# The first attention stage: work begun per half of a batch, q and k stacked on every seventh partition, score tiles in a ring of three banks

### What is the reference?

```python
q = heads(x @ wq + bq)                    # B, 16 heads, S, 16
k = heads(x @ wk + bk)
v = heads(x @ wv + bv)
scores = jnp.einsum('bhqd,bhkd->bhqk', q, k) / jnp.sqrt(jnp.float32(hd))
rel = pos[None, :] - pos[:, None]
scores = scores + (slopes[:, None, None] * rel + causal)[None]
attn = jax.nn.softmax(scores, axis=-1)
out = jnp.einsum('bhqk,bhkd->bhqd', attn, v)
return out.transpose(0, 2, 1, 3).reshape(B, S, D) @ wo + bo
# then: layer norm; top-1 mixture of 8 experts and a shared one; layer norm;
# gated linear attention; layer norm; attention and a second mixture of experts; layer norm
```

### Which lines change?

- The projections run in the order batch, half of the features, q or k. ScalarE takes the high part from PSUM with the bias added, VectorE the rest from PSUM; there is no float32 copy of q and k any more, and the factor 0.25 moves into the exponential's scale.
- Each 128-feature half of a batch is stored, and stacked in five sets (heads 0 to 3, 4 to 7, 8 to 15 of batch 0; two sets of 8 heads of batch 1). Batch 1 is projected between tiles of the first pass.
- A slot's 16 rows lie on every seventh partition (slot s on s, s+7, s+14, ...), 112 partitions in all; the seventh slot holds bias and maxima, which are split in two parts and no longer three.
- q stacks are loaded on SyncE's queue, k stacks, bias rows and maxima on GpSimd's. The loads of wo, x and bo follow the stacks, the add of bo to x is GpSimd's.
- The first pass has 88 fills in place of 128 tiles: up to four heads share a PSUM bank, one mask matmul and one reduction. Fills, turned maxima and turned outputs share a ring of banks 5, 6 and 7. 17 fills come ahead of the second pass, 19 in the first group's units and 11 in each later group's.
- ScalarE copies the output of a group, which VectorE did. Experts 0 to 4 are loaded between the stores of maxima.

```diff
-        QK6 = [cut(21504 + 8192 * w, 8192, BF16) for w in range(2)]
+        QK_PARTS = cut(0, 3 * B * QT * S // 2, BF16).rearrange("p (n x t) -> p n x t", n=B * QT, x=3)
+        QK_REST = cut(6144, 2 * S).rearrange("p (i t) -> p i t", i=2)
+        QK_STACK = [cut(21504 + 8192 * n, 8192, BF16).rearrange("p (h t) -> p h t", h=H) for n in range(2)]
+        STACK_ROWS = [[t[s:ROWS:SLOTS7, :, :] for s in range(SLOTS7)] for t in QK_STACK]
+        MAX_HL = cut(42496, 2 * P, BF16)[0:4 * QT, :].rearrange("p (i a n) -> p i a n", i=2, a=2)
...
-        max_rest = cut(42496, P)[0:4 * QT, :]
...
-        Q_SLOT = [0, 0, 1, 1, 0, 2]
-        K_SLOT = [0, 1, 0, 1, 2, 0]
+        SLOT_PARTS = [[0, 0, 1, 1, 0, 2], [0, 1, 0, 1, 2, 0]]
+        BIAS_SLOT = 6
+        MAX_ROWS = slice(SLOTS7 * 4 + BIAS_SLOT, ROWS, SLOTS7 * 8)
+        STACKED = [(0, 0, 4), (0, 4, 4), (1, 0, 8), (2, 0, 8), (3, 0, 8)]
+        STACK_OF = [0, 1, 2, 2, 3, 3, 4, 4]
+        PROJ = [(c, j, w) for c in range(B) for j in range(2) for w in range(2)]
+        PROJ_BANK = [0, 1, 2, 3, 1, 2, 3, 4]
+        V_BANK = [4, 0, 0, 1]
+
+
+        FILLS = [(0, (0, 1, 2, 3)), (1, (0, 1)), (1, (2, 3)), (2, (0,)), (2, (1,)), (2, (2,)), (2, (3,)),
+                 (3, (0,)), (3, (1,)), (3, (2,)), (3, (3,))]
+        N_FILLS = len(FILLS)
+        FIRST_FILLS = 17
+        UNITS_A = [(G, j) for G in range(GROUPS) for j in range(QT)]
+        STEP_FILLS = [[5, 5, 5, 4]] + [[3, 3, 3, 2]] * (GROUPS - 1)
...
+        def stack_slot(n, w, s):
+
+            quarter, first, heads = STACKED[n]
+            c, h = quarter // 2, quarter % 2 * 8 + first
+            return (STACK_ROWS[w][s][:, h:h + heads, c * S:(c + 1) * S],
+                    scratch[w, SLOT_PARTS[w][s], HD0 * h:HD0 * (h + heads), c * S:(c + 1) * S]
+                    .rearrange("(h d) t -> d h t", d=HD0))
...
-            for c in range(B):
-                for w, src in ((0, io["q_bias_rows"]), (1, io["k_bias_rows"])):
-                    dst = QK6[w].rearrange("p (h t) -> p h t", h=H)[96:P, :, c * S:(c + 1) * S]
-                    sp.dma_start(dst, src.rearrange("h r t -> r h t")).then_inc(sem("bias_rows_in"), 16)
-            for n in range(8):
-                c, w, j = n // 4, n // 2 % 2, n % 2
-                sp.wait_ge(sem("split_done"), n + 1)
-                sp.dma_start(scratch[w, :, j * P:(j + 1) * P, c * S:(c + 1) * S].rearrange("q p t -> p q t"),
-                             parts[:, n]).then_inc(sem("parts_stored"), 16)
-                if n % 4 == 3:
-
-                    sp.wait_ge(sem("parts_stored"), 64 * (c + 1))
-                    for w2, slots in ((0, Q_SLOT), (1, K_SLOT)):
-                        for s, part in enumerate(slots):
-                            dst = QK6[w2].rearrange("p (h t) -> p h t", h=H)[16 * s:16 * s + 16, :, c * S:(c + 1) * S]
-                            sp.dma_start(dst, scratch[w2, part, :, c * S:(c + 1) * S]
-                                         .rearrange("(h d) t -> d h t", d=HD0)).then_inc(sem(f"stacked{c}"), 16)
-
-            for k in range(GROUPS):
-                b, g = k // 4, k % 4
-                sp.wait_ge(sem("max_part3"), k + 1)
-                sp.dma_start(max_rows[k].rearrange("q x n -> x q n"), max_parts[:, k % 2])\
-                    .then_inc(sem("maxima_stored"), 16)
-                sp.wait_ge(sem("maxima_stored"), 16 * (k + 1))
-                sp.dma_start(QK6[0].rearrange("p (h t) -> p h t", h=H)[108:111, 4 * g:4 * g + 4, b * S:(b + 1) * S],
-                             max_rows[k].rearrange("q (h i) n -> q h (i n)", h=4))\
-                    .then_inc(sem(f"max_rows_in{k % 2}"), 16)
+            for w, name in enumerate(("L0_attn_wq", "L0_attn_wk")):
+                sp.dma_start(W_A[w], io[name].rearrange("(k p) n -> p k n", p=P)).then_inc(sem("w_qk0"), 16)
+
+            def store_parts(n):
+
+                c, j, w = PROJ[n]
+                wait(sp, sem(f"parts_stored{w}"), 16 * (n // 2))
+                sp.wait_ge(sem("a_parts"), n + 1)
+                sp.dma_start(scratch[w, :, j * P:(j + 1) * P, c * S:(c + 1) * S].rearrange("x p t -> p x t"),
+                             QK_PARTS[:, n, :, :]).then_inc(sem(f"parts_stored{w}"), 16)
+
+            def stack_q(n):
+
+                quarter, first, heads = STACKED[n]
+                sp.wait_ge(sem("parts_stored0"), 16 * (quarter + 1))
+                wait(sp, sem(f"stacked_q{n % 2}"), 96 * (n // 2))
+                for s in range(BIAS_SLOT):
+                    sp.dma_start(*stack_slot(n, 0, s)).then_inc(sem(f"stacked_q{n % 2}"), 16)
+
+            def store_maxima(k):
+                sp.wait_ge(sem("a_taken"), TAKEN["maxima", k])
+                wait(sp, sem(f"maxima_stored{k % 2}"), 16 * (k // 2))
+                sp.dma_start(max_rows[k].rearrange("a q n -> q a n"), MAX_HL[:, k % 2, :, :])\
+                    .then_inc(sem(f"maxima_stored{k % 2}"), 16)
+
+            def load_experts(slots):
...
+            store_parts(0)
+            store_parts(1)
+            stack_q(0)
+            stack_q(1)
+            store_parts(2)
+            store_parts(3)
+            stack_q(2)
+            store_maxima(0)
+            for n in (4, 5):
+                store_parts(n)
+            stack_q(3)
+            for n in (6, 7):
+                store_parts(n)
+            stack_q(4)
+            sp.dma_start(W_A[3], io["L0_attn_wo"].rearrange("(k p) n -> p k n", p=P)).then_inc(sem("w_o0"), 16)
+            sp.dma_start(X[:, :, :], io["x"].rearrange("(t p) n -> p t n", p=P)).then_inc(sem("x_in"), 16)
+            sp.dma_start(biasrow[:, 1, :], io["L0_attn_bo"].rearrange("(o n) -> o n", o=1).to_broadcast([P, D]))                .then_inc(sem("x_in"), 16)
+            store_maxima(1)
+            store_maxima(2)
+            for w in range(2):
+                sp.wait_ge(sem(f"parts_stored{w}"), 64)
+            for k in range(3, GROUPS):
+                load_experts((k - 3,))
+                store_maxima(k)
...
+
+                pool.wait_ge(sem("parts_stored1"), 16 * (STACKED[n][0] + 1))
+                wait(pool, sem(f"stacked_k{n % 2}"), 96 * (n // 2))
+                for s in range(BIAS_SLOT):
+                    pool.dma_start(*stack_slot(n, 1, s)).then_inc(sem(f"stacked_k{n % 2}"), 16)
+
+            def load_maxima(k):
+                b, g = k // 4, k % 4
+                pool.wait_ge(sem(f"maxima_stored{k % 2}"), 16 * (k // 2 + 1))
+                pool.dma_start(QK_STACK[0][MAX_ROWS, 4 * g:4 * g + 4, b * S:(b + 1) * S],
+                               max_rows[k].rearrange("a (h i) n -> a h (i n)", i=QT))\
+                    .then_inc(sem(f"max_rows_in{k % 2}"), 16)
...
-            pool.wait_ge(sem("stacked1"), 192)
+            stack_k(0)
+            stack_k(1)
+            stack_k(2)
+            load_bias_rows(1)
+            load_maxima(0)
+            stack_k(3)
+            stack_k(4)
+            load_maxima(1)
+            load_maxima(2)
+            pool.wait_ge(sem("x_in"), 32)
+            nc.gpsimd.tensor_tensor(X[:, :, :], X[:, :, :], biasrow[:, 1, :].unsqueeze(1).to_broadcast([P, TT, D]),
+                                    ALU.add).then_inc(sem("x_plus_bo"), 1)
+            for k in range(3, GROUPS):
+                load_maxima(k)
...
+            def fill(k):
+
+                b, g, i, heads = heads_of(k)
+                w, bank, n = (i + 1) * P, ring_bank(("fill", k)), len(heads)
+                if k % N_FILLS == 0:
+                    n_loads = STACK_OF[4 * b + g]
+                    pe.wait_ge(sem(f"stacked_q{n_loads % 2}"), 96 * (n_loads // 2 + 1))
+                    pe.wait_ge(sem(f"stacked_k{n_loads % 2}"), 96 * (n_loads // 2 + 1))
+                    pe.wait_ge(sem(f"bias_rows_in{b}"), 32)
+                ring_free(("fill", k))
+
+                for at in range(n):
+                    h = 4 * g + heads[at]
+                    nc.tensor.matmul(PS[:, bank, at * w:(at + 1) * w], stacked(0, b, h, i * P, w), stacked(1, b, h, 0, w),
+                                     start=at == 0, stop=False, skip_group_check=True)
+                by_head = PS[:, bank, 0:n * w].rearrange("p (h k) -> p h k", h=n)
+                ins = nc.tensor.matmul(by_head[:, :, i * P:w], identb[:, :],
+                                       maskb[:, :].unsqueeze(1).to_broadcast([P, n, P]), start=False, stop=True,
+                                       skip_group_check=True)
+                ins.then_inc(sem("a_filled"), 1)
+                if k % N_FILLS == 0 and k > 0:
+                    turn_maxima(k // N_FILLS - 1)
+                if k == GROUPS * N_FILLS - 1:
+                    turn_maxima(GROUPS - 1)
...
+            pe.wait_ge(sem("warm_set"), 1)
+            keep_warm(7, 14)
+            for n in range(4):
+                project(n)
+            project_v(0)
+            project_v(1)
             pe.wait_ge(sem("consts_in"), 64)
-            pe.wait_ge(sem("bias_rows_in"), 64)
-            pe.wait_ge(sem("stacked0"), 192)
```

(229 more changed lines are left out.)

205 lines of the change are left out of this document (54 added, 151 removed).

### Where does the old version spend its time?

The page is one execution under the profiler, slowest core; times in us unless marked ns, Lnnn a source line. Parts: engine busy times, 40 slices in busy tenths (PEclk is TensorE's granted clock), DMA queues, the critical chain, the costliest instruction groups (busy, mean ns, idle before and its releaser), DMA issues. The chain is left out here.

```text
span 1112.1 us, 15726 instructions
## 1 busy us (share of the span) xinstructions
PE 983.0 (88%) x5489; PEld 714.4 (64%) x5502; DVE 639.5 (58%) x1379; ACT 402.4 (36%) x850; POOL 290.8 (26%) x352
## 2 busy tenths in 40 slices
PE   9066888999994988888999999999999789999995
PEld 4023445566662344456888888888888668888884
DVE  5164764422224346686777777777777646544445
ACT  4003454222120622234555555554555432222222
POOL 1000000200005065423434344333440304433420
PEclk9557999999997999998999999999999999999998
DMA  9993009501113200001121111211101105334321
GB/s 261 123 146 89 4 4 359 198 19 34 47 34 116 75 1 1 29 1 38 39 77 39 39 39 39 77 39 39 39 10 39 58 19 162 107 109 124 100 71 38
DMA packets 44474, 80.06 MB, mean 72 GB/s; under 512 B 5280, under 2 KB 30096, under 8 KB 44400
## 3 DMA queue, kind: packets, MB, share of 16 engines
q1 hardware_dynamic: 40544, 73.03, 23.8%
q0 software_dynamic: 1264, 4.06, 1.1%
q10 hardware_dynamic: 2592, 2.00, 0.8%
HBM read 69.74 MB, written 9.34 MB: 71 GB/s over the span
## 5 line engine op out<-in xcount | busy, mean ns | idle before, releaser
L1564 POOL CAST WP_high<-A 128x256 fp32r<-128x256 f32 x128 | 52.9, 413 | 239.6 <-DVE rinv L1350 233.3
L1250 ACT ACTIVATE A<-PS,negmax 128x128 f32<-128x128 f32 (+3 forms) x128 | 67.6, 528 | 130.3 <-DVE negmax L1344 130.3
L1566 POOL TENSOR_TENSOR WP_low<-A,WP_high 128x256 fp32r<-128x256 f32 x128 | 98.7, 771 | 10.2
L1998 DVE TENSOR_REDUCE negmax<-PS 128x1 f32<-128x128 f32 (+3 forms) x128 | 58.8, 485 | 61.3 <-PE PS L1798 61.2
L1455 ACT ACTIVATE A<-PS 128x512 f32<-128x512 f32 x50 | 29.8, 598 | 141.5 <-PE PS L1495 141.5
L1495 PE MATMUL PS<-XT_high,W_high 128*128 128x512 f32 x200 | 78.6, 393 | 0.5 <-DVE XT_low L1197 0.5
L1637 DVE TENSOR_TENSOR A<-PS,A 128x512 f32<-128x512 f32 x44 | 30.4, 691 | 83.8 <-PE PS L1495 80.0
L1495 PE MATMUL PS<-XT_high,W_low 128*128 128x512 f32 x200 | 78.2, 391 | 0.0
L1495 PE MATMUL PS<-XT_low,W_high 128*128 128x512 f32 x200 | 78.1, 391 | 0.0
L1353 DVE TENSOR_SCALAR A<-A,rinv 128x128 f32<-128x128 f32 (+3 forms) x128 | 74.8, 584 | 4.5
L1796 PE MATMUL PS<-A 128*128 128x256 bf16 (+3 forms) x117 | 37.5, 338 | 35.9 <-DMA A<-qk_parts 28.0
(11 more groups left out here) (282 smaller groups left out, 2614.8 us busy)
## 6 DMA issues: line engine op xcount, KB each, us to landing
A<-in_w_qkv SPq DMA_DIRECT2D x16, 768.0 KB, 4.5
A<-in_w_chunks SPq DMA_DIRECT2D x25, 384.0 KB, 3.4
A<-in_L_w_gate_up SPq DMA_DIRECT2D x8, 1024.0 KB, 13.2
A<-qk_parts SPq DMA_DIRECT2D x24, 256.0 KB, 14.6
A<-in_L_w_down SPq DMA_DIRECT2D x8, 512.0 KB, 12.2
A<-in_w_o SPq DMA_DIRECT2D x16, 256.0 KB, 2.7
A<-cw_rows SPq DMA_DIRECT2D x8, 512.0 KB, 4.0
qk_parts<-A SPq DMA_DIRECT2D x8, 384.0 KB, 11.5
```

What stands on the lines that cost most here:

```text
L1250: nc.scalar.activation(PB1[:, N % 4, 0:w], PS[:, N % 2, 0:w], ACT.Exp, bias=negmax[:, N % 8:N % 8 + 1], accum_out=rowsum[:, N % 8:N % 8 + ...
L1564: nc.gpsimd.tensor_copy(WP[m % 2][0][:, half], raw).then_inc(sem("d_w_high"), 1)
L1566: nc.gpsimd.tensor_tensor(WP[m % 2][1][:, half], raw, WP[m % 2][0][:, half].bitcast(F32), ALU.subtract)\
L1998: nc.vector.tensor_reduce(negmax0[:, b, bass.ds(QT * h + i, 1)], PS[:, 6 + i % 2, 0:(i + 1) * P], AX_X, ALU.max, negate=True).then_inc(sem ...
```

### How long did it take before?

| what | value |
|---|---|
| median of three runs | 1119.19 us |
| the profiled execution | 1113.86 us |
| its span in the profile | 1112.1 us |
| TensorE matmuls busy | 983.0 us, 88% |
| VectorE busy | 639.5 us, 58% |
| ScalarE busy | 402.4 us, 36% |
| GpSimd busy | 290.8 us, 26% |

### What was expected?

Transfers were taken to bound the kernel first, TensorE afterwards. A 40 us earlier second pass, less 3, plus 3, less 4, gave about 36 us and 1083 us; range 1066 to 1100 in 8 cases of 10.

### Did it help?

New time over old: 0.9664, so faster.

The changed kernel takes 1078.31 us, the median of four runs (1077.06 to 1080.23), where the kernel before took 1118.37 in its own four. The ratio is 0.9664 with a 95% interval of 0.9637 to 0.9691: 3.4% faster, about 40 us.

The account below looks back on a forecast made before the run.

Parts of the forecast that it names:

- The rate of the stack loads: Loading q and k stacks: 16 neighbouring partitions hold loads to about 120 GB/s, every seventh does not; at 120, gain about 25 us.
- Work per half: Before the first fill: first half stored at about 16 us, only 4 heads needed, so first fill at 27 us.
- Two queues: Stack loading: no gain of its own was claimed; k loads on GpSimd's queue might be issued so slowly that maxima come late.
- the road to 1124 us: Strongest counter-case: slow k loads and strided rows, group 1's maxima near 100 us, 28 units at 2.75 us; slower 0.04.
- The start of the second pass: After first fill at 27 us, fills, batch 1's projections and half of v take about 25 us: start near 52, 40 earlier.
- The new wait at the fifth unit: In the second pass: group 1's maxima stored and read behind batch 1's 24 stack loads, 4 to 10 us of new wait.
- More work in the pass, fewer masks and the third bank: Second pass: 81% of first pass left, not 73%, some 3 us more; fewer mask matmuls and third bank return about as much.

### Why was the prediction right, and what its terms were worth?

The main cause of the 40 us: the transfers that stack q and k were what the first stage waited for, and the change lets the second pass of the attention start 47.0 us earlier (first transposed score matmul at 44.7 us and not 91.7). It gives back 10.2 us inside the pass, 93.9 us long and not 83.7, and the spans differ by the rest, 36.8 us. Of the parts of the change the placing of the rows is the largest: alone it made the kernel before about 24 us faster, and everything else together the remaining 14 or so.

- **The rate of the stack loads.** The prediction blamed 16 neighbouring partitions as a narrow target. That held. With the rows alone moved, to every eighth partition, in the kernel before, the same transfers ran at 198 GB/s and not 118 and the kernel took 1092.7 us against 1117.6; with the rows alone put back in the changed kernel it took 1095.2 against 1078.3. The prediction said that with stacks at their old rate the gain would be about 25 us; with the rows put back it was 22, though the loads, now on two queues, then ran at about 165 GB/s and not 120.
- **Work per half.** With stacks and first fills (the first score tiles) held back to whole batches the changed kernel took 1091.1 us, 12.8 more, its first fill at 35.9 us and not 22.1. The prediction had this as part of its 40 us.
- **Two queues.** The prediction gave this no gain of its own and feared GpSimd's slow issues. With the k stacks back on SyncE's queue the kernel took 1084.2 us, 5.9 more: SyncE needs 0.60 us an issue, and the first fill came 2.9 us later. GpSimd issued in 0.53 us, and the maxima of group 1 were in at 65.6 us and not near 100, so the fear, the road to 1124 us, was unfounded. Its sum doesn't come out either: 100 us and 28 units at 2.75 are 177, no later than the 180 at which the prediction had the old pass end.
- **The start of the second pass: mis-sized.** "Starts near 52, 40 us earlier" was off by 7 us. The first fill came at 22.1 us and not 27, and from it to the second pass it took 22.6 us, not 25: 47.0 us earlier. The last 3.1 of these 22.6 us TensorE stood idle; the profile names nothing that it waited for, but the program waits there for the copies of v, the last of which VectorE ended at 44.6 us.
- **The new wait at the fifth unit.** A unit is four heads and one key tile; the fifth is the first that needs the maxima of group 1, which the prediction saw stored and read behind all stacks. Forecast 4 to 10 us, with 4 in the sum; measured 7.2. The place was right and the size within the span, the cause only in part. Between the stacks and the maxima's store SyncE's queue also held the loads of wo, x and bo, 1.4 MB (store issued at 55.0 us, in at 63.4). With the store moved ahead of them it was in at 57.9, but then the 8 KB read on the other queue took about 5 us beside x and bo, and the wait was still 5.5 us; the kernel took 1076.5 us, not told apart from 1078.3. The Trainium skill, page "DMA: Bandwidth & Descriptors", section "Queues, rings and completion order", says that a queue's descriptors are consumed in ring order and that queues share the same 16 engines in turn; the 8.4 us of the store behind x agree with the first. The second isn't shown by these runs: the read landed at 63.2 us, 1.6 us after the last of the large loads beside it.
- **More work in the pass, fewer masks and the third bank: "3 less, plus 3".** The prediction put 3 us for first-pass work that now falls into the second pass, and took as much back for fewer mask matmuls and a third PSUM bank. Their sum was 3.0 us more, not 0: 93.9 less 83.7 less the wait of 7.2. The starts of the groups (44.7, 65.6, 79.2 and 90.1 us, against 91.7, 102.2, 113.9 and 125.5) show where: the first group took 20.8 us and not 10.5, of which 7.2 are the wait, and the second 13.6 and not 11.7, 5.1 us more without the wait; the groups after it gave 2.1 back, the next three with 10.9 us each and not 11.7. The granted clock was 0.80 and 0.81 in the first two groups, where the kernel before had 0.86 and 1.00; how the 5.1 us divide between the clock and the displaced fills was not separated. The share of first-pass work ahead of the pass was also counted in fills: 17 of 88 fills are 27 of the 128 tiles, so 79% was left and not 81. With one head in each fill a group took 11.74 us again, so merging does bring its part; no run shows a gain from the third bank.

In the traces' own terms: forecast 40 - 3 + 3 - 4 = 36 us, shown 47.0 - 3.0 - 7.2 = 36.8 us. A start forecast 7 us too late and a give-back forecast 6 us too small cancelled. The direction and the mechanism were right, but that the total came so close is luck. Rows, halves and the second queue each cost 16.9, 12.8 and 5.9 us when undone alone, 35.6 us in sum against 40; as they act on the same transfers, that sum is no proof that they are all of it.

### What carries over to other kernels?

When a load to few partitions runs well below what the same queue moved a moment earlier at the same DMA share, look at which partitions it writes: spreading 16 rows over the 128 is free for a matmul that contracts over all slots at once, as the order of rows inside the sum is free (the second pass took 84.1 us with the rows spread and 83.7 without). It isn't quite free for the queue: a load to spread rows took SyncE 0.60 us to issue and one to neighbouring rows 0.43, so that small loads come to be bound by their issues. Then split the chain so that the first consumer needs only the first piece, and read the start of the next pass, not the share of busy time. A few KB that the next matmul waits for must not travel behind or beside a megabyte that nobody needs yet; on another queue it is still slowed (here the wait was 7.2 us behind it and 5.5 beside it).

### What did the runs show of the hardware that had not been expected?

- Loads of 16 rows in runs of 1 KB, queued one behind another, ran at 118 GB/s to neighbouring partitions and 198 GB/s to every eighth, with the DMA engines about equally busy (share 1.17 and 1.15): busy engines do not tell that a transfer goes at its best rate. Neighbouring rows on two queues gave about 165 GB/s (share 1.10).
- The placing of the rows also shows in the time of an issue on SyncE: a median of 0.60 us in the changed kernel, 0.43 with neighbouring rows in the same kernel; on GpSimd it was 0.53 in both.
- A reduction of 512 columns took VectorE 685 ns with one result and 690 with two or four, and 287 ns for 128 columns alone.
- 8 KB read on GpSimd's queue landed in about 5 us while 1 MB of x was loaded on SyncE's. In the changed kernel the eight such reads took 2.1 to 5.6 us, with a median of 5.0; the later ones stand beside loads of the experts' weights and hold up nothing.
- In the changed kernel TensorE idled from 58.4 to 65.6 us; it was granted 0.50, 1.2 GHz, in the window from 64 to 68 us, and 1.00, 2.4 GHz, from 72 on.
